# Edge counting of a two-layer graph network: loops over pairs of steps with constant buffer addresses, rows of 256 edges, one packed bound a tile, row statistics between tiles

### What does this kernel compute?

```python
x, src, dst = _rec_inputs()          # (1250, 512), (21250,), (21250,); dst sorted
edge_index = jnp.stack([src, dst])
x = x + _L0_gnn_ref(_layernorm(x), edge_index, W, b, gamma, beta)
#   loop = arange(n); row = [src, loop]; col = [dst, loop]
#   deg = segment_sum(ones, col); dinv = rsqrt(deg)
#   out = segment_sum(dinv[row] * dinv[col] * (x @ W.T)[row], col)
x = x + _L0_ffn_ref(_layernorm(x)[None], Wq, bq, keys, w_down, w_up)[0]
x = x + _L1_gnn_ref(_layernorm(x), W, b, src, dst)
#   h = x * deg_out**-0.5; agg = segment_sum(h[src], dst) * deg_in**-0.5
x = x + _L1_ffn_ref(_layernorm(x)[None], W)[0]
```

### What does the change do?

Rows of edges are 256 long (84 of them), and a step still takes four columns, now two rows. A tile takes one step and then a loop over pairs of steps, so that both steps of a pair address their halves of `ohs`, `ohb` and `far` by constants; the column of `key` and `neg` is still a register. Columns beyond the last row hold 8192, which matches no node. `ohb` holds two steps instead of four, and ScalarE waits for its half between Abs and Relu instead of before Abs. The number of pairs and the shift are packed into one integer a tile, loaded during the tile before; the end of one tile is the start of the next. The packed value goes from PSUM to SBUF in one VectorE operation with no ScalarE copy. VectorE signals every second column. The row statistics move between the tiles (two in each of the first five, aggregated in the sixth).

```diff
--- before.py
+++ after.py
@@ -38,11 +38,16 @@
 HK = H * 8
 EPS = 1e-5
 BPS = 4
-SPAN = BPS * P
+SPAN = BPS // 2 * P
 NS = -(-E // SPAN)
 TAIL = E - (NS - 1) * SPAN
 NO_NODE = 4096
 FAR = 1000.0
+NOWHERE = 8192.0
+ROUND = 8388608.0
+KEYS = 2 * (NS + 6)
+END = 4096
+SHIFT = 2048
...
@@ -141,8 +146,8 @@
     k.em = k.outT[0:NS, 0:2 * SPAN].bitcast(I32)
     k.emf = k.outT[0:NS, 2 * SPAN:4 * SPAN]
     k.code = k.big[0:NS, 2400:2400 + 2 * SPAN]
-    k.key = k.dinvB[:, 256:256 + BPS * NS]
-    k.neg = k.dinvB[:, 256 + BPS * NS:256 + 2 * BPS * NS]
+    k.key = k.dinvB[:, 256:256 + KEYS]
+    k.neg = k.dinvB[:, 256 + KEYS:256 + 2 * KEYS]
     k.iota = k.big[:, 7680:7680 + NPAD].bitcast(F16)
     k.ones = k.big[:, 16128:16256]
     k.iotai = k.big[:, 5120:5120 + 2 * NPAD].bitcast(I32)
...
@@ -475,6 +478,8 @@
     pool.memset(k.ones, 1.0)
     pool.memset(k.zero, 0.0)
     pool.memset(k.eps[:, :], EPS)
+    pool.memset(k.key[:, 2 * NS:KEYS], NOWHERE)
+    pool.memset(k.neg[:, 2 * NS:KEYS], NOWHERE)
     pool.iota(k.iotai, pattern=[[1, 2 * NPAD]], base=-NPAD, channel_multiplier=0)
     pool.iota(k.thri[:, :], pattern=[[P, NT]], base=0, channel_multiplier=0)
     pool.iota(k.qcoli[:, :], pattern=[[0, 1]], base=0, channel_multiplier=1)
@@ -483,14 +488,14 @@
     pool.affine_select(out=k.ident[:, :], in_=k.ident[:, :], compare_op=ALU.not_equal, fill=1.0, base=0,
                        pattern=[[-1, P]], channel_multiplier=1)
 
-    pool.affine_select(out=k.lt[:, 0:NT], in_=k.lt[:, 0:NT], compare_op=ALU.is_ge, fill=1.0, base=0,
-                       pattern=[[-1, NT]], channel_multiplier=1)
-    pool.affine_select(out=k.lt[:, NT:2 * NT], in_=k.lt[:, NT:2 * NT], compare_op=ALU.is_gt, fill=1.0, base=0,
+    pool.affine_select(out=k.lt[:, :], in_=k.lt[:, :], compare_op=ALU.is_gt, fill=float(END), base=0,
                        pattern=[[-1, NT]], channel_multiplier=1)
     pool.tensor_copy(k.thr[:, :], k.thri[:, :])
     pool.tensor_copy(k.iota8[:, :], k.iota8i[:, :])
     pool.tensor_copy(k.iota8h[:, :], k.iota8i[:, :])
     pool.drain()
+    pool.affine_select(out=k.lt[:, :], in_=k.lt[:, :], compare_op=ALU.is_ge, fill=float(END - 2 * BPS), base=0,
+                       pattern=[[-1, NT]], channel_multiplier=1)
     pool.tensor_scalar(k.qcol[:, 0:1], k.qcoli[:, :], -FAR, None, ALU.add)
     pool.tensor_scalar(k.qcol[:, 1:2], k.qcoli[:, :], 1.0, None, ALU.add)
     pool.tensor_scalar(k.bins[:, :], k.iota8[:, 0:BINS - 1], 0.5, -1.5, ALU.mult, ALU.add)
@@ -558,30 +563,37 @@
 
 
 
+def pairs_of(eng, k, t):
+
+    word = eng.value_load(k.bnd[0:1, t:t + 1], min_val=END, max_val=(NS // 4 * NT + 1) * END - 1)
+    return eng.snap(word >> 12), eng.snap((word & (END - 1)) - SHIFT)
+
+
+def column(eng, k, value):
+    return k.nc.s_assert_within(eng.snap(value), 0, KEYS - 2 * BPS,
+                                skip_runtime_bounds_check_because="first <= pair < end, so 2 lo <= col < KEYS - BPS")
+
+
 def act_program(act, k):
     copy = ACT.Copy
     act.wait_ge(k.consts, 1)
 
     act.wait_ge(k.edgeT_ready, 1)
     for c, table in enumerate((k.key, k.neg)):
-        ins = act.activation(table.rearrange("p (q b) -> p b q", b=BPS),
-                             k.tr[c][:, 0:BPS * NS].rearrange("p (b q) -> p b q", b=BPS), copy)
+        ins = act.activation(table[:, 0:2 * NS].rearrange("p (q b) -> p b q", b=2),
+                             k.tr[c][:, 0:2 * NS].rearrange("p (b q) -> p b q", b=2), copy)
     ins.then_inc(k.edgeT_done, 1)
-    act.wait_ge(k.row_ready, 1)
-    act.activation(k.row[:, :], k.tr[0][0:1, 0:3 * NT], copy).then_inc(k.lh_ready, 1)
-
-    def near(t, n, shift):
-        q = k.nc.s_assert_within(act.snap(n + shift), 0, NS - 1,
-                                 skip_runtime_bounds_check_because="first <= n < end, so lo <= q < hi <= NS")
-        half = act.snap((n & 1) * (BPS * P))
-        quarter = act.snap((n & 3) * (BPS * P))
-        act.wait_ge(k.oh_used, n * BPS + BPS)
+    act.drain()
+
+    def near(t, col, half, n):
+
         for b in range(BPS):
-            act.activation(k.far[:, bass.ds(half + b * P, P)], k.iota[:, NPAD + t * P:NPAD + (t + 1) * P], ACT.Abs,
-                           bias=k.neg[:, bass.ds(q * BPS + b, 1)])
+            act.activation(k.far[:, (half * BPS + b) * P:(half * BPS + b + 1) * P],
+                           k.iota[:, NPAD + t * P:NPAD + (t + 1) * P], ACT.Abs, bias=k.neg[:, bass.ds(col + b, 1)])
         act.drain()
-        act.activation(k.ohb[:, bass.ds(quarter, BPS * P)], k.far[:, bass.ds(half, BPS * P)], ACT.Relu, bias=k.ones[:, 0:1],
-                       scale=-1.0).then_inc(k.ohb_ready, 1)
+        act.wait_ge(k.oh_used, n * 2 + 2)
+        act.activation(k.ohb[:, half * BPS * P:(half + 1) * BPS * P], k.far[:, half * BPS * P:(half + 1) * BPS * P],
+                       ACT.Relu, bias=k.ones[:, 0:1], scale=-1.0).then_inc(k.ohb_ready, 1)
 
     def keep_counts(t):
         at = k.AT[:, :].rearrange("p (j c) -> p j c", c=NPAD)
@@ -590,15 +602,18 @@
                        copy).then_inc(k.at_done, 1)
 
     act.wait_ge(k.bounds_ready, 2)
+    first, (end, shift) = 0, pairs_of(act, k, 0)
     for t in range(NT):
-        first = act.value_load(k.bnd[0:1, t:t + 1], min_val=0, max_val=NS * NT)
-        end = act.value_load(k.bnd[0:1, t + NT:t + NT + 1], min_val=1, max_val=NS * NT + 1)
-        shift = act.value_load(k.bnd[0:1, t + 2 * NT:t + 2 * NT + 1], min_val=-NS * NT, max_val=NS)
-        near(t, first, shift)
+        near(t, column(act, k, first * (2 * BPS) + shift), t % 2, first * 2 + t)
         if t:
             keep_counts(t - 1)
-        with act.Fori(act.snap(first + 1), end) as n:
-            near(t, n, shift)
+        if t + 1 < NT:
+            ahead = pairs_of(act, k, t + 1)
+        with act.Fori(first, end) as pair:
+            col = column(act, k, pair * (2 * BPS) + shift + BPS)
+            near(t, col, (t + 1) % 2, pair * 2 + (t + 1))
+            near(t, col + BPS, t % 2, pair * 2 + (t + 2))
+        first, (end, shift) = end, ahead
 
     def degree_roots(t0, t1, n):
         act.wait_ge(k.degs_ready, n)
@@ -815,36 +830,30 @@
     dve.tensor_scalar(pos, hi, 0.0, None, ALU.is_gt)
     dve.tensor_scalar(hi, hi, 1.0, None, ALU.max)
     dve.drain()
-    dve.tensor_tensor(lo, lo, pos, ALU.mult)
-    dve.drain()
-    dve.tensor_tensor(ln, hi, lo, ALU.subtract)
+    dve.tensor_scalar(lo, lo, pos, 2.0, ALU.mult, ALU.mult)
+    dve.drain()
+    dve.scalar_tensor_tensor(ln, lo, -0.5, hi, ALU.mult, ALU.add)
+    dve.drain()
+    dve.tensor_scalar(ln, ln, 0.25, -0.125, ALU.mult, ALU.add)
+    dve.drain()
+    dve.tensor_scalar(ln, ln, ROUND, None, ALU.add)
+    dve.drain()
+    dve.tensor_scalar(ln, ln, -ROUND, 1.0, ALU.add, ALU.max)
     dve.drain().then_inc(k.bounds_ready, 1)
-    dve.wait_ge(k.x_in, 32)
-    for t in range(3):
-        dve.bn_stats(k.st[:, t * 6:t * 6 + 6], k.x[:, t * D:(t + 1) * D])
-
-    dve.wait_ge(k.lh_ready, 1)
-    dve.tensor_copy(k.bnd[:, 0:2 * NT], k.row[:, NT:3 * NT])
-    dve.tensor_tensor(k.bnd[:, 2 * NT:3 * NT], k.row[:, 0:NT], k.row[:, NT:2 * NT], ALU.subtract)
+    dve.wait_ge(k.row_ready, 1)
+    dve.tensor_scalar(k.bnd[:, :], k.acc[1][0:1, 0:NT], float(SHIFT), None, ALU.add)
     dve.drain().then_inc(k.bounds_ready, 1)
-    for t in range(3, NT):
-        dve.bn_stats(k.st[:, t * 6:t * 6 + 6], k.x[:, t * D:(t + 1) * D])
-    dve.drain()
     mv = k.mv[:, :].rearrange("p (c t) -> p t c", c=2)
-    for t in range(NT):
-        ins = dve.bn_aggr(mv[:, t, :], k.st[:, 6 * t:6 * t + 6])
-    ins.then_inc(k.stats0, 1)
     dve.wait_ge(k.edgeT_done, 1)
 
-    def marks(t, n, shift):
-        q = k.nc.s_assert_within(dve.snap(n + shift), 0, NS - 1,
-                                 skip_runtime_bounds_check_because="first <= n < end, so lo <= q < hi <= NS")
-        half = dve.snap((n & 1) * (BPS * NPAD))
+    def marks(t, col, half, n):
         for c in range(BPS):
             if c % 2 == 0:
-                dve.wait_ge(k.oh_used, n * BPS + c + 2 + 2 * BPS)
-            dve.tensor_scalar(k.ohs[:, bass.ds(half + c * NPAD, NPAD)], k.iota[:, t * P:t * P + NPAD], k.key[:, bass.ds(q * BPS + c, 1)], None,
-                              ALU.is_equal).then_inc(k.oh_ready, 1)
+                dve.wait_ge(k.oh_used, n * 2 + (c // 2 + 1))
+            ins = dve.tensor_scalar(k.ohs[:, (half * BPS + c) * NPAD:(half * BPS + c + 1) * NPAD],
+                                    k.iota[:, t * P:t * P + NPAD], k.key[:, bass.ds(col + c, 1)], None, ALU.is_equal)
+            if c % 2 == 1:
+                ins.then_inc(k.oh_ready, 1)
 
     def sum_counts(t):
         dve.wait_ge(k.at_done, t + 1)
@@ -854,17 +863,29 @@
                           k.AT[:, :].rearrange("p (j c) -> p c j", c=NPAD)[:, t * P:(t + 1) * P, :],
                           AX.X, ALU.add).then_inc(k.dsum_ready, 1)
 
+    first, (end, shift) = 0, pairs_of(dve, k, 0)
     for t in range(NT):
-        first = dve.value_load(k.bnd[0:1, t:t + 1], min_val=0, max_val=NS * NT)
```

(82 more changed lines are left out.)

### Where does the old version spend its time?

The page is one execution under the profiler, slowest core; times in us unless marked ns, Lnnn a source line. Parts: engine busy times, 40 slices in busy tenths (PEclk is TensorE's granted clock), DMA queues, the critical chain, the costliest instruction groups (busy, mean ns, idle before and its releaser), DMA issues.

```text
span 1357.2 us, 16428 instructions
## 1 busy us (share of the span) xinstructions
PE 1161.3 (86%) x3844; PEld 566.4 (42%) x3845; DVE 943.7 (70%) x2771; ACT 520.7 (38%) x1280; POOL 654.3 (48%) x706
## 2 busy tenths in 40 slices
PE   0788889996499999899898999989999799889098
PEld 0444445554254444444444444444444233334043
DVE  4777785022669997887978879788797866665211
ACT  1677730053644544344344444434443333320010
POOL 2000000000376677777777776777767777530212
PEclk9999999997599999999999999999999999999599
DMA  8400000000399999999999999999999999943443
GB/s 344 171 1 0 1 1 0 0 0 0 125 410 409 370 409 409 410 408 409 409 408 410 409 409 409 409 409 409 409 409 401 410 409 409 406 159 144 181 149 117
DMA packets 105765, 378.76 MB, mean 279 GB/s; under 512 B 11824, under 2 KB 11826, under 8 KB 104536
## 3 DMA queue, kind: packets, MB, share of 16 engines
q0 software_dynamic: 94720, 343.40, 63.7%
q1 hardware_dynamic: 10968, 34.48, 6.9%
HBM read 359.53 MB, written 19.41 MB: 279 GB/s over the span
## 4 chain that ended last, share of the span: by engine, by line
PE 44%; DVE 15%; DMA 13%; POOL 11%; issue 8%; ACT 5%; DVEq 4%; ACTq 0%; POOLq 0%; SPq 0%
PE tr L1433 17%; DMA AT<-in_wdu,idx 7%; POOL big L511 6%; PE acc L1312 6%; DMA big<-in_wdu,idx 4%; PE acc L1292 4%; POOL AT L511 4%; PE acc L1410 4%; PE acc L1385 3%; DVE big L1116 3%; PE tr L1484 3%; PE tr L1460 3%; DVE outT L846 2%; PE acc L1396 2%; DVE AT L1116 2%
## 5 line engine op out<-in xcount | busy, mean ns | idle before, releaser
L511 POOL DMA_INDIRECT big<-in_wdu,idx x466 | 439.8, 944 | 500.5 <-DVE idx L1056 348.8
L1433 PE MATMUL tr<-big,diag 128*128 128x512 f32 x932 | 434.1, 602 | 34.1 <-ACT diag L736 33.7
L736 ACT ACTIVATE diag<-ident,inner 128x128 f32<-128x128 f32 x640 | 221.6, 393 | 472.0 <-DVE inner L1116 470.6
L1116 DVE CUSTOM_DVE_ANT_0 big<-big,acc,prob 128x512 f32<-128x512 f32 x466 | 327.6, 742 | 79.7 <-DMA big<-in_wdu,idx 78.4
L1433 PEld LDWEIGHTS tr<-big,diag 128*128 128x128 f32 x932 | 168.5, 190 | 258.1 <-issue 166.9
L511 POOL DMA_INDIRECT AT<-in_wdu,idx x174 | 168.7, 970 | 61.6 <-issue 48.7
L1433 PE MATMUL tr<-AT,diag 128*128 128x512 f32 x348 | 163.3, 602 | 8.9 <-ACT diag L736 8.8
L1292 PE MATMUL acc<-outT,diag 128*128 x612 | 120.4, 347 | 40.3 <-DVE outT L846 18.7
L1116 DVE CUSTOM_DVE_ANT_0 AT<-AT,acc,prob 128x512 f32<-128x512 f32 x174 | 122.4, 742 | 33.5 <-DMA AT<-in_wdu,idx 33.1
L846 DVE TENSOR_SCALAR outT<-big 128x1280 f16 x204 | 98.0, 548 | 34.8 <-PE acc L1292 30.0
L1433 PEld LDWEIGHTS tr<-AT,diag 128*128 128x128 f32 x348 | 62.7, 190 | 90.5 <-issue 62.2
(11 more groups left out here) (234 smaller groups left out, 1056.5 us busy)
## 6 DMA issues: line engine op xcount, KB each, us to landing
sorted_rows<-big SPq DMA_DIRECT2D x8, 1280.0 KB, 17.4
big<-in_we SPq DMA_DIRECT2D x8, 1024.0 KB, 15.1
big<-in_wdu,idx POOLq DMA_INDIRECT x466, 10.6
x<-sorted_rows SPq DMA_DIRECT2D x14, 512.5 KB, 3.4
AT<-in_wdu,idx POOLq DMA_INDIRECT x174, 10.8
x<-in_x SPq DMA_DIRECT2D x1, 2304.0 KB
qk<-in_wq SPq DMA_DIRECT2D x1, 2048.0 KB, 19.8
big<-in_w0t SPq DMA_DIRECT2D x1, 1024.0 KB, 27.5
```

Source lines behind the costliest of these rows:

```text
L511: pool.indirect_dma_start(out=k.slot[r * GS + s], out_offset=None, in_=k.wdu_d, in_offset=bass.IndirectOffsetOnAxis(ap=k.idx[i % 2][:, j:j ...
L736: ins = act.activation(k.diag[:, c * P:(c + 1) * P], k.ident[:, :], ACT.Relu, scale=k.inner[:, j:j + 1])
L1116: ins = dve.tensor_tensor_reduce(out=row, in0=row, in1=k.Y[i % 2], scale=k.prob[:, (i % 2) * HK + j:(i % 2) * HK + j + 1], scalar=0.0, op0 ...
L1433: ins = pe.matmul(k.O[i % 2], k.diag[:, c:c + P], row, start=(g == 0 and s == 0), stop=(g == NG - 1 and s == GS - 1))
```

### What were the times without the change?

| | |
|---|---|
| time, median of 3 | 1358.37 us (1356.52 to 1358.5) |
| profiled execution | 1359.03 us, span 1357.2 us |
| mean granted TensorE clock | 0.966 of full speed |
| busy over the span: PE / DVE / ACT / POOL | 86% / 70% / 38% / 48% |
| first and last counting matmul begin and end | 35.76 us, about 188 us |
| 37 to 188 us: granted clock | 1.00 |
| L1292 counting matmuls, x612 | 120.4 us busy |
| L846 one-hot columns on VectorE, x204 | 98.0 us busy |
| L580 and L583, tables on ScalarE, x204 and x51 | 64.7 and 36.8 us busy |
| L853 sums for the degrees, x10 | 23.4 us busy |
| L824 and L831 row statistics, x10 | 6.2 us busy |

### What did the forecast say?

TensorE was taken to pace the counting loops, with everything behind waiting for them. Terms of -3, -10 (about 4 given back), -5, -6.5 and -3 us summed to about -23.5 us: 1335 us expected, between 1325 and 1346.

### Faster or slower?

Faster: a run takes 2.4% less time than it did.

The kernel takes 1325.26 us (median of four, 1324.04 to 1325.96) against 1357.89 us: a ratio of 0.976, 95% interval 0.9743 to 0.9777, or 32.6 us less.

A forecast was written before the change was run, and what follows sets the result against it.

The forecast's parts named there:

- the gaps were TensorE's own and not VectorE's: Counting loops: gaps of 0.48 us between steps read as register work, waits and branch of TensorE's loop, despite VectorE as releaser.
- the gaps' term: Counting loops: half the branches and no address arithmetic save about 0.25 us at each of 40 steps, -10 us.
- Tile starts: Start of each counting tile: one bound loaded ahead saves 0.6 us off nine tiles, -5 us.
- given back by the other engines: Counting loops: ScalarE's count copies and two-deep table, VectorE's 2.33 us sum and two statistics take back about 4 us.
- The start: Before the counting loops: one load and statistics moved behind, -6.5 us; shorter passes and fewer transposes, -3 us.
- The passes over the edges: Before the loops: about eight passes run on rows half as long and four transposes go, -3 us.
- The number of steps: Counting matmuls: 51 steps become 50 with 256-edge rows, -3 us.
- The rival, that a table of two steps on ScalarE would pace every step at 3.35 us,: Counting loops: about 167 us instead of 152, kernel about 1364 us; no own chance given, slower overall 0.03.
- a saving in the counting reach the end whole: Behind counting: everything waits for its last tile, so a saving there should reach the kernel's end whole.

### Why the prediction of 1335 us had the right way and mechanism, and its largest term half its size

The kernel took 1325.26 us, 32.6 us less than before, where the prediction's sum came to 23.5 us; 1325 us was the lower end of its range. The parts of the 35.2 us by which counting ends earlier, read from the two timelines: the start 11.8 us, gaps between steps in the eight inner tiles 20.5 us, starts of those tiles 1.6 us, one step fewer 2.2 us, and 0.9 us lost in the first and last tiles. Behind the counting 2.0 us were lost again.

**The main cause.** In the counting loops TensorE's own queue of small instructions set the pace, and the change emptied it. Before the change a step had twelve matmuls, an address instruction in front of each, the arithmetic of the two buffer halves, four computed waits and a branch, and took 2.33 us with a gap of 0.46 to 0.48 us behind it. After it, with constant addresses, two waits and half a branch, a step takes 2.20 us with no gap (48 matmuls in 8.82 us). With address registers, a step-by-step loop and four waits put back on TensorE alone, the changed kernel took 1344.93 us in place of 1325.26, and the step was 2.33 + 0.46 us again: 19.7 of the 32.6 us. The rest is in the main the start. The parts, with the time of the eight tiles between the first and the last (granted clock 1.00 in all):

| put back on TensorE in the changed kernel | kernel, us | eight inner tiles, us |
|---|---|---|
| nothing | 1325.26 | 99.8 |
| four waits | 1324.58 | 99.5 |
| address registers, pairs kept | 1334.64 | 106.6 |
| address registers, step-by-step loop | 1333.37 | 109.5 |
| address registers, step-by-step loop, four waits | 1344.93 | 117.6 |
| the kernel before (42 steps there, not 40) | 1357.89 | 126.3 |

Address registers alone are worth 6.8 us in these tiles, the extra branches on top 2.9 us, and the waits on top 8.1 us, though four waits alone cost nothing. The costs don't add up one by one. The gaps stood where a loop is entered and at its branches, none between the two steps of a pair. Why the small instructions are paid for there, and not where they stand, is open. The gap at a pair's branch was larger (4.90 us for two steps, 0.57 us over two unhindered ones of 2.165 us from start to start) than at a single step's (2.50 us, 0.34 us over one), so a fixed cost at each branch, hidden better by a longer body, does not fit as it stands (the run with pairs has one more addition a step). A step-by-step loop with constant addresses was not tried (with two buffers the address alternates from step to step), so what the branch costs by itself is not shown. The Trainium skill (Perfetto Trace Analysis, Sequencer Loop) says that a sequencer reads one instruction after the other, pushes an engine's instructions into its queue, and carries out control instructions itself; the runs agree, as gaps of 0.17 to 0.48 us came and went with such instructions alone.

**That the gaps were TensorE's own and not VectorE's** was read rightly from the trace, against the releaser that the row named. The run with all three costs back on TensorE, and VectorE's pairs and constant addresses kept, shows it: the gap came back and the row named VectorE again. VectorE signalled every column in it, but that change together with four waits cost nothing by itself (1324.58 us).

**The size of the gaps' term was the step that failed.** The prediction took 0.25 us off each of 40 steps in the loops, 10 us. In the eight inner tiles alone it was 20.5 us. From start to start a step inside a loop took 2.8 us before (2.5 us where the loop is entered) and 2.17 us after (60 matmuls and then the closing ones in 10.83 us). Before, those tiles took 126.3 us: 42 steps of 2.166 us are 91.0 us, the times from a tile's closing matmuls to the next tile's first sum to 14.8 us, and the other 20.5 us are gaps, 0.60 us in the mean at 34 places, now gone. The prediction missed two things. The gap vanished where it was expected to halve. And a gap of 0.48 us cost more than it showed: a piece of twelve matmuls that stands alone is drawn as 2.33 us in the changed kernel too (2.32 us at 137.63 us), but 48 in a row take 8.82 us, (8.82 - 2.33) / 3 = 2.16 us for each further step. A lone piece's drawn end is thus some 0.17 us later than the next step can start when one follows at once. The first and last tiles gained nothing from the gaps: the first took 13.6 us in place of 13.2, the last 15.2 us for five steps in place of 12.6 us for four, 1.7 us of it at a lower granted clock (last section).

**Tile starts** were put at 5 us gained and about 4 us given back by the other engines, 1 us in all. Measured, what the eight inner tiles take beyond their steps and loop gaps fell from 14.8 to 13.2 us, by 1.6 us: about as much as the two figures leave, though how much was gained and how much given back is not shown. By tile it was 1.8 to 2.0 us before, 1.5 us after in tiles without statistics and 1.8 to 1.9 us with them. The three things named were the right ones: TensorE stands 1.3 us behind ScalarE's table at a tile's second step, or 1.4 us behind VectorE where it has the sum (2.36 us) and two statistics (1.29 us) to do between tiles.

**The start** was put at 9.5 us earlier and came 11.84 us earlier (first counting matmul at 35.76 and 23.92 us). The statistics ahead of the loops are worth 5.5 us of start (29.40 us with them put back), but 1.6 us of that is paid in the tiles, and the whole kernel lost 4.9 us with them ahead. One load of bounds instead of three: VectorE stood 2.06 us in place of 4.24 us. The passes over the edges: the first begins 1.3 us earlier, since the edges arrive at 11.13 us instead of 12.42, and the bounds' matmul follows 8.3 us later instead of 12.1 us; together 5.1 us against the 3 us of the prediction. The parts sum to more than 11.84 us because the first table of ScalarE, which was long ready before, now ends at 23.86 us and holds TensorE: it starts 1.98 us behind VectorE's first column, 1.16 us with the statistics in front.

**The number of steps** was right: 51 before, 50 after.

**The rival, that a table of two steps on ScalarE would pace every step at 3.35 us,** did not come about, and no row of the kernel before gives the 3.35 us: ScalarE made a step's table in about 2.05 us (2.11 us before the change), less than TensorE's 2.17 us, and held it up only at a tile's second step, behind the copy of a finished tile.

**Where the saving went.** The prediction let a saving in the counting reach the end whole. Counting ends 35.2 us earlier and the span is 33.2 us shorter. Behind the counting the shares were: 2.3 us more gained up to the first gather (a matter of the granted clock, below), 3.1 us lost in the gather stage (863.3 us before, 866.4 us after, from the first gather to the last graph matmuls) and 1.3 us lost in the expert stage. One of the 3.1 us is again the clock: 18 matmuls near that stage's end took 9.68 us at 0.83 of full speed before and 10.75 us at 0.74 after. What makes the rest is open: no run aimed at it, and the changed kernel and those with parts put back took between 1000.5 and 1004.2 us from the first gather to the end, the kernel before 998.5 us in its one profiled execution.

### What carries over to other kernels?

In a loop whose operands moved by a register, an address instruction stood in front of every matmul; run such a loop over as many steps as there are buffers, so that addresses become constants, before thinning waits, which were free once the addresses were constants. A gap at every turn of a loop, "<-issue" in the weight loads' row, was the engine's own queue here, whatever engine the matmul row named as its releaser; price it by the start-to-start time against a long unbroken run of the same matmuls. Compare such variants on the stretch that they change, at one granted clock, and not on the total alone: 1333.37 and 1334.64 us hid a difference of 2.9 us the other way. In an experiment that puts registers back, look at the compiled instructions: a parity that the compiler can prove is folded, and the run tests nothing.

### What did the runs show of the hardware that was not expected?

The stretch from GELU's table load to the first gather took 44.5 us before and 42.1 us after with the same work. The middle 15 us of it, in the kernel before and then in the changed one (length, busy time of PE, PEld, DVE, ACT and POOL, then granted clock, DMA share, GB/s):

```profile
329.00:344.00 15.00, 11.63 (x70) 8.62 (x69) 7.79 (x30) 4.98 (x12) 0.00 (x0) 0.84 0.00 1
```

```profile
294.00:309.00 15.00, 10.34 (x72) 7.09 (x70) 9.72 (x37) 5.95 (x13) 0.00 (x0) 0.90 0.00 0
```

The stretches on both sides were granted 0.50 to 0.55 of full speed, near the 1.2 GHz level; in this one TensorE was granted 0.84 of full speed before and 0.90 after, and did two matmuls more in 1.3 us less busy time. Every kernel of this study had one of the two lengths, 42.1 to 42.3 us or 44.3 to 44.5 us. The run with a wait for every column ended its counting 3.3 us earlier than the changed kernel (149.24 against 152.51 us), drew the long one, and had only 0.8 us of it left at the first gather. So 2.3 us of a total can hang on which length a kernel draws; what decides it no run shows.

The counting's own end is not free of the clock either. The last 48 matmuls of the changed kernel's last tile, first as a row of the timeline, then their first 1.9 us in the form above:

```profile
142.17 10.50 PE L1304 MATMUL acc<-outT,diag 128*128 128x512 f16 x48 [0.54 <-DVE outT L853]
...
142.10:144.00 1.90, 1.83 (x5) 0.74 (x6) 1.90 (x6) 1.82 (x5) 0.00 (x0) 0.53 0.00 0
```

The same of the run with a signal and a wait for every column, here the first 2.5 us:

```profile
140.58 8.83 PE L1302 MATMUL acc<-outT,diag 128*128 128x512 f16 x48
...
140.50:143.00 2.50, 2.42 (x14) 1.32 (x15) 2.50 (x7) 2.29 (x7) 0.00 (x0) 1.00 0.00 0
```

At 0.53 of full speed, near 1.2 GHz, for 3.6 us the piece took 1.7 us longer. TensorE had done only 0.38 us of work in the 2.2 us before it, 0.38 us in 1.8 us where the clock stayed at 1.00. The drop also stood in the run with the statistics in front (0.57) and in the one with registers and a step-by-step loop (0.56), not in the one with registers and pairs, where TensorE had the same 0.38 us of work in 2.5 us; so the length of the idle time alone does not decide it. In the first tile the weight loads of three matmuls came 1.07 us apart in place of 0.53 us at first, for about 5.5 us in the changed kernel, 3.6 us with a signal for every column and 3 us in the kernel before. TensorE had been idle for over 4 us before in each. The view gives the granted clock there as 1.00, so the matmuls' own spacing is the better witness.
